# Copying each chunk's embeddings on ScalarE instead of VectorE

**Trace summary.** One profiled execution on the slowest core, in us unless ns is written; L12 is line 12 of the kernel. 1 busy time (PEld: TensorE's weight loads), 2 busy tenths in 40 slices (PEclk: granted clock), 3 DMA queues, 4 the chain that ended last, 5 costly groups with the idle time before them and its releaser, 6 DMA issues.

```text
span 2573.9 us, 45887 instructions
## 1 busy us (share of the span) xinstructions
PE 2398.4 (93%) x11792; PEld 2078.6 (81%) x11792; DVE 2017.5 (78%) x5521; ACT 538.5 (21%) x1188; POOL 1416.7 (55%) x1015
## 2 busy tenths in 40 slices
PE   0699999999999999999999799999999999999999
PEld 0588888888888888888888688888888888888885
DVE  4388888888788888888788888878877888888784
ACT  4222222222222222222222311111111111111111
POOL 6377766777657777556665544344434444344430
PEclk9999999999999999999999899999999999999999
DMA  6343333333333333333334521222122212221210
GB/s 175 70 88 72 72 72 78 72 73 72 77 77 73 72 72 72 77 72 72 73 79 104 150 50 40 46 49 49 40 46 49 49 41 45 49 49 42 44 37 0
DMA packets 422061, 169.76 MB, mean 66 GB/s; under 512 B 145922, under 2 KB 421392, under 8 KB 422009
## 3 DMA queue, kind: packets, MB, share of 16 engines
q1 hardware_dynamic: 417017, 167.96, 29.1%
q0 software_dynamic: 4992, 1.29, 0.6%
HBM read 149.95 MB, written 19.17 MB: 66 GB/s over the span
## 4 chain that ended last, share of the span: by engine, by line
PE 85%; issue 7%; DVE 4%; POOL 3%; DMA 1%; DVEq 0%; ACT 0%; SPq 0%; ACTq 0%; POOLq 0%
PE y_ps L1009 17%; PE y_ps L1012 16%; PE y_ps L1010 16%; PE y_ps L1011 16%; PE zo_ps L996 10%; PE zo_ps L997 5%; PE z_ps L985 4%; DVE acc L860 3%; POOL area L529 2%; PE z_ps L986 2%; POOL po_lo L324 0%; DVE w_st L311 0%; POOL area L320 0%; PE xa_ps L973 0%; DVE x L838 0%
## 5 line engine op out<-in xcount | busy, mean ns | idle before, releaser
L860 DVE SCALAR_TENSOR_TENSOR acc<-y_ps,x,acc 128x200 f32<-128x200 f32 x4736 | 1647.8, 416 | 427.3 <-PE y_ps L1012 404.2
L1009 PE MATMUL y_ps<-w_hi,hT 128*128 128x500 f32 (+1 forms) x2048 | 806.5, 394 | 88.2 <-DVE acc L860 82.7
L1010 PE MATMUL y_ps<-w_hi,hT 128*128 128x500 f32 (+1 forms) x2048 | 787.3, 384 | 0.0
L1012 PE MATMUL y_ps<-w_st,hT 126*128 126x500 f32 (+1 forms) x2048 | 786.7, 384 | 0.0
L1011 PE MATMUL y_ps<-w_lo,hT 128*128 128x500 f32 (+1 forms) x2048 | 785.9, 384 | 0.0
L1009 PEld LDWEIGHTS y_ps<-w_hi,hT 128*128 128x128 f32 x2048 | 389.7, 190 | 171.7 <-DVE acc L860 102.3
L535 POOL TENSOR_TENSOR hT<-h_raw,hT 128x128 fp32r<-128x128 f32 x128 | 59.3, 464 | 827.0 <-ACT hT L696 827.0
L1011 PEld LDWEIGHTS y_ps<-w_lo,hT 128*128 128x128 f32 x2048 | 385.7, 188 | 70.9
L1012 PEld LDWEIGHTS y_ps<-w_st,hT 126*128 126x128 f32 x2048 | 386.1, 189 | 69.7
L1010 PEld LDWEIGHTS y_ps<-w_hi,hT 128*128 128x128 f32 x2048 | 390.3, 191 | 58.1
L324 POOL TENSOR_TENSOR po_lo<-area,po_hi 117x1280 fp32r<-117x1280 f32 x127 | 379.8, 2990 | 27.3 <-ACT po_hi L704 26.7
(11 more groups left out here) (89 smaller groups left out, 1396.7 us busy)
## 6 DMA issues: line engine op xcount, KB each, us to landing
area<-z_turned SPq DMA_DIRECT2D x384, 195.0 KB
area<-x_turned SPq DMA_DIRECT2D x64, 409.5 KB
z_turned<-z_turn SPq DMA_DIRECT2D x512, 28.0 KB, 1.6
h_raw<-z_turned SPq DMA_DIRECT2D x128, 64.0 KB
h_raw<-z_turned SPq DMA_DIRECT2D x384, 21.0 KB
area<-w_dram SPq DMA_DIRECT2D x38, 200.0 KB
near_out<-x_turned SPq DMA_DIRECT2D x128, 58.5 KB
area<-w_dram SPq DMA_DIRECT2D x114, 65.6 KB
```

The lines of the kernel that those rows point to most:

```text
L860: nc.vector.scalar_tensor_tensor(out=to, in0=part, scalar=scale, in1=to if f >= 2 else zo_sb[:, u, f * O:(f + 1) * O], op0=ALU.mult, op1=A ...
L1009: nc.tensor.matmul(y, hT[:, u, 0, :], w_hi[:, cols], start=True, stop=False)
L1010: nc.tensor.matmul(y, hT[:, u, 1, :], w_hi[:, cols], start=False, stop=False)
L1012: nc.tensor.matmul(y, hT[0:RS, u, 2, :], w_st[0:RS, cols], start=False, stop=True).then_inc(y_done, 1)
```

**Starting point.**

| | before |
|---|---|
| time, median of 3 runs | 2576.32 us (2576.06 to 2579.57) |
| the profiled execution | 2575.68 us, span 2573.9 us |
| TensorE matmul busy | 2398.4 us (93%) |
| VectorE busy | 2017.5 us (78%) |
| GpSimd busy | 1416.7 us (55%) |
| ScalarE busy | 538.5 us (21%) |
| chain that ended last | PE 85%, issue 7%, DVE 4%, POOL 3% |

**Reference program.**

```python
x0 = x; h = x; xs = []                      # x: (512, 39, 16), the gathered rows
for W, b in ((W0, b0), (W1, b1), (W2, b2)):  # W0: (200, 39, 39); W1, W2: (200, 39, 200)
    z = jnp.einsum('bfd,bgd,ofg->bod', x0, h, W) + b[None, :, None]
    h = jax.nn.relu(z)
    xs.append(h)
z = jnp.sum(jnp.concatenate(xs, axis=1), axis=2)      # (512, 600)
h = jnp.concatenate([z, dense_ctx], axis=1)
h = jnp.maximum(h @ W_top1 + b_top1, 0.0)
h = jnp.maximum(h @ W_top2 + b_top2, 0.0)
y = h @ W_top3
```

**Change tried.** The copy `x0_all` to `x0` leaves VectorE's list (a `tensor_scalar` times 1.0) and enters ScalarE's (an `activation` with Copy), after the ReLU of the chunk before and ahead of the rounding of the next hidden state. In ScalarE's prologue, `take_chunk(4)` and `hidden_hi(0, 0)` go ahead of `take_z0(1)`, and `product_hi(2, 0)` ahead of `pairs_hi(0, 0)`. The diff, its core:

```diff
@@ -708,12 +708,17 @@
                 wait(act, z_done, n - 1)
                 nc.scalar.activation(zo_sb[:, u, :], zo_ps[:, 0:2 * O], ACT.Copy).then_inc(zo_copied, 1)
 
+            def take_x0(n, u, c):
+                wait(act, z_done, n - 1)
+                nc.scalar.activation(x0[:, u, :], x0_all[:, c, 0:F], ACT.Copy).then_inc(x0_ready, 1)
+
             def step1(c):
                 u = c % 2
                 if has(c + 4):
                     take_near(c + 4, u)
                 if c >= 1:
                     relu12(c - 1)
+                take_x0(c + 1, 1 - u, c + 1)
                 hidden_hi(c + 1, 1 - u)
                 pairs_hi(c + 1, 1 - u)
                 if has(c + 3):
@@ -727,6 +732,7 @@
 
             def step2(c, u):
                 relu12(NCH + c - 1)
+                take_x0(NCH + c + 1, 1 - u, c + 1)
                 hidden_hi(NCH + c + 1, 1 - u)
                 pairs_hi(NCH + c + 1, 1 - u)
                 take_zo(NCH + c + 1, 1 - u)
@@ -744,12 +750,13 @@
             take_chunk(3)
             product_hi(1, 1)
             take_near(3, 1)
+            take_x0(0, 0, 0)
+            take_chunk(4)
+            hidden_hi(0, 0)
             take_z0(1)
             relu0(1)
-            hidden_hi(0, 0)
+            product_hi(2, 0)
             pairs_hi(0, 0)
-            take_chunk(4)
-            product_hi(2, 0)
             take_z0(2)
             take_zo(0, 0)
             relu0(2)
@@ -758,6 +765,7 @@
                 step1(c)
 
             relu12(NCH - 3)
+            take_x0(NCH - 1, 1, NCH - 1)
             pairs_hi(NCH - 1, 1)
             hidden_hi(NCH - 1, 1)
             take_zo(NCH - 1, 1)
...
@@ -830,12 +841,6 @@
                 if not isinstance(i, int) or i >= 2:
                     dve.wait_ge(z1t_stored[u], uses(i, u, 64) - 64)
                 nc.vector.transpose(z1_turn[:, u, :], z1_pos[:]).then_inc(z1_turned, 1)
-
-            def take_x0(n, u, c):
-                wait(dve, z_done, n - 1)
-                if isinstance(n, int) and n < NCH:
-                    dve.wait_ge(x0_row, 2 * n + 1)
-                nc.vector.tensor_scalar(x0[:, u, :], x0_all[:, c, 0:F], 1.0, None, ALU.mult).then_inc(x0_ready, 1)
 
             def scale_unit(layer, n0, u0, order, pos, between):
                 second, k = order[pos]
@@ -886,19 +891,13 @@
                         z0_add(c + 3)
                     elif q == 8 and has(c + 3):
                         turn0(c + 3, 1 - u)
-                    if q == 12:
-                        take_x0(c + 1, 1 - u, c + 1)
                 for pos in range(NU):
                     scale_unit(1, c, u, ALONE, pos, between)
 
-            def step2(c, u, final=False):
+            def step2(c, u):
                 n = NCH + c
-
-                def between(q):
-                    if q == 12 and not final:
-                        take_x0(n + 1, 1 - u, c + 1)
                 for pos in range(NU):
-                    scale_unit(2, n, u, ALONE, pos, between)
+                    scale_unit(2, n, u, ALONE, pos, lambda q: None)
 
             def split_due(g):
                 return 18 + 3 * g // 2
@@ -931,7 +930,6 @@
             turn0(0, 0)
             dve.wait_ge(z0_mm, 1)
             rest0(dve, nc.vector, 1)
-            take_x0(0, 0, 0)
             z0_add(1)
             turn0(1, 1)
             product_out(dve, nc.vector, 0, 0)
@@ -946,24 +944,18 @@
             def between_closing(q):
                 if q == 3:
                     turn1(NCH - 3, 1)
-                if q == 6:
-                    take_x0(NCH - 1, 1, NCH - 1)
                 if q == 26:
                     turn1(NCH - 2, 0)
-                    take_x0(NCH, 0, 0)
 
             def between_opening(q):
                 if q == 3:
                     turn1(NCH - 1, 1)
-                    take_x0(NCH + 1, 1, 1)
-                if q == 27:
-                    take_x0(NCH + 2, 0, 2)
 
             pair_step(1, CLOSING, NCH - 2, 0, between_closing)
             pair_step(2, OPENING, NCH, 2 * NY, between_opening)
             over_pairs(dve, 2, NCH - 2, step2)
             step2(NCH - 2, 0)
-            step2(NCH - 1, 1, final=True)
+            step2(NCH - 1, 1)
 
         @block.tensor
         def _(pe):
```

More of the change, by code:

```diff
@@ L767, in _ @@
             relu12(NCH - 2)
+            take_x0(NCH, 0, 0)
             round_weights(1, NOG + 7, NOG + 10)
@@ L772, in _ @@
             relu12(NCH - 1)
+            take_x0(NCH + 1, 1, 1)
             hidden_hi(NCH + 1, 1)
@@ L777, in _ @@
             relu12(NCH)
+            take_x0(NCH + 2, 0, 2)
             hidden_hi(NCH + 2, 0)
```

**Effect.** Run time went down by 3.6%.

The kernel after takes 2484.58 us (median of 4 runs, 2484.35 to 2487.04) against 2576.61 us for the kernel before (a fourth run is added to the three of the table above): a ratio of 0.9643, 95% interval 0.9626 to 0.9659, or 92 us less. The span of the profiled execution is 2482.7 us, against 2573.9.

The account below looks back on a forecast made before the run. The prediction took TensorE, busy 93% of the span, as the bound. From 2576.3 us it took 67.6 of waits and 4 for the prologue and added 4 given back: 2509 us, range 2499 to 2526.

Parts of the forecast that it names:

- Main cause: Layer 1: VectorE's copy is shut out during GpSimd's product, costing TensorE about 1.2 us in about 57 steps.
- What a stop of TensorE costs: Layer 1, 150 to 1350 us: TensorE's 56 idle waits for VectorE, 67.6 us in all, go.
- About 4 us given back because GpSimd would end last: Steps falling from 20.3 to about 19.2 us: GpSimd, busy some 16, sometimes ends last; about 4 us return.
- The prologue at 4 us net: Prologue: earlier first hidden state and fourth window shrink waits of 2.67 and 2.36 us, worth an estimated 4 us.
- ScalarE carries the copy for nothing: ScalarE, busy 21% of the span: the copy takes about 0.25 us, ready a step before use; nothing added.
- layer 2 gains nothing: Layer 2: nothing is gained from moving the copy, as TensorE does not wait there.
- The contrary case: Outer pairs: ScalarE's copy is held or delays rounding, 2.9 us reaching TensorE in 64 steps; about 2685 us; slower: 0.02.

**Why the prediction was right or wrong.**

**Main cause: right.** The prediction said that VectorE's copy of a chunk's 39 embeddings was being held for as long as GpSimd's product ran, that this made VectorE late in emptying a bank of PSUM, and that TensorE, the bound, paid for it. That is where 83 of the 92 us came from. With the copy left on VectorE as the same instruction, but issued after half 0 of the chunk's 16 halves instead of half 12, where GpSimd's product is over, the kernel took 2494.07 us instead of 2575.81, and the copy 0.32 us on average instead of 2.39. With the copy at its old moment but written as a reduction over one element, it took 0.18 us beside a GpSimd product of 2.95 us, and the kernel 2494.64 us. Moving the copy to ScalarE alone gave 2492.88 us. All three ways out of the collision are worth 81 to 83 us. The multiply-adds were not held, as the prediction had it: in the kernel before, 829 of them ran wholly inside a product of GpSimd and took 0.416 us on average, as the others did.

The Trainium skill, page "SBUF — State Buffer", section "Who interferes with whom", states this rule: VectorE and GpSimd share one pair of SBUF ports as an exclusive lock, which a VectorE instruction takes in a two-port mode that `tensor_scalar` can enter and `tensor_reduce` on trn2 can't, and whoever comes second is blocked until the first is done. By that rule the copy waits out GpSimd's product (in the kernel before one copy ran from 603.75 to 606.63 and the product from 603.67 to 606.58, and each of the 57 held copies ends 0.04 or 0.05 us after its product: the trace agrees), the reduction does not (0.18 us: it agrees), and ScalarE's copy would not (in the kernel after one such copy began 0.58 us into a product of 3.08 us and took 0.22 us: it agrees). No run here shows the ports themselves, only who is held and for how long.

**What a stop of TensorE costs: wrong, and this is the step that took the time out of the range.** The prediction put the gain in layer 1 at the 67.6 us that TensorE stood idle there, waiting for VectorE. The steps of layer 1 got faster by 83.0 us: 58 of them (a step is the time from one chunk to the next), went from 20.74 us to 19.31. This step of the prediction alone was 15.4 us too small, and 2509 less 15.4 is already below the range's 2499. In the same 58 steps TensorE had 57 waits before, 68.4 us in all. The missing 14.6 us are in how the waits are counted. The timeline of TensorE before, around the stop that the prediction looked at:

```profile
604.82 0.34 PE L1011 MATMUL y_ps<-w_lo,hT 128*128 128x400 f32 x1
605.00 0.34 PE L1012 MATMUL y_ps<-w_st,hT 126*128 126x400 f32 x1
607.02 0.50 PE L1009 MATMUL y_ps<-w_hi,hT 128*128 128x500 f32 x1 [1.68 <-DVE acc L860]
607.35 0.39 PE L1010 MATMUL y_ps<-w_hi,hT 128*128 128x500 f32 x1
607.58 0.39 PE L1011 MATMUL y_ps<-w_lo,hT 128*128 128x500 f32 x1
```

Matmuls overlap: these are 0.34 us long but start every 0.18. Without the stop the next would have started at 605.18, so it came 1.84 us late, not 1.68, as the idle time is counted from the end of the last matmul at 605.34. The one after it started 0.33 us later where 0.23 is the pace: another 0.10. A stop of 1.68 us costs 1.94, 0.26 more. It is the same in all the steps with a wait but the last: each is longer than 19.31 by its wait and 0.24 to 0.28 us more. Times 57 waits that is 14.8 us, and 68.4 + 14.8 = 83.2 against 83.0 measured. The 0.26 us count as busy, not as idle. The windows of the 58 steps (stretch, length, busy us and count of TensorE, weight loads, VectorE, ScalarE, GpSimd, then clock, DMA share and GB/s), before:

```profile
163.96:1367.02 1203.06, 1134.63 (x5742) 990.59 (x5742) 977.95 (x2552) 289.97 (x688) 808.21 (x571) 1.00 0.34 73
```

and after:

```profile
157.73:1277.78 1120.05, 1120.05 (x5742) 994.56 (x5742) 853.90 (x2494) 297.10 (x747) 808.62 (x571) 1.00 0.37 79
```

With the same 5742 matmuls at the same clock TensorE is busy 14.6 us less, which is the part that the waits do not list.

**About 4 us given back because GpSimd would end last: wrong.** In the kernel after TensorE is busy 1050.00 of 1050 us from 150 to 1200, and its 58 steps take 19.20 to 19.32 us each; GpSimd was never what TensorE waited for there. Two readings behind the term were off: GpSimd is busy 13.9 us of a step, before and after (808 us in 58 steps), and not some 16, and a step before took 20.74 us and not 20.3.

**The prologue at 4 us net: right in kind, a little small.** With the prologue alone rearranged the kernel took 2567.78 us, 8.0 less (interval 5 to 13), and in the trace of the kernel after the first outer sums are copied 6.7 us earlier, the fourth 6.2. The wait for the first hidden state went from 2.7 us to 0.3, and the wait of 2.4 us for the embeddings of the next chunk that ScalarE rounds is gone.

**ScalarE carries the copy for nothing, and layer 2 gains nothing: right.** The copy takes 0.22 us on ScalarE, and a step of layer 2 is 17.15 us both before and after. In layer 2 none of the 60 copies on VectorE from 1500 us on met an instruction of GpSimd; they took 0.17 or 0.18 us and held nobody up.

The sum with the right sizes: 83.0 in the steps, 6.2 in the prologue, 0.3 from there to the last copy of the outer sums and 1.7 behind it; that is the 91.2 us between the two spans. Of the 24.4 us between the predicted 2509 and the measured 2484.6, 15.4 are the cost of the stops, 4 the time not given back, 2.5 the prologue and 1.7 the end; 0.8 is left.

The 1.7 us at the end are TensorE's clock, which the prediction did not have. In both kernels TensorE stands idle for 3.36 us ahead of the final perceptron. The windows just behind it (same columns as above), before:

```profile
2544.00:2546.00 2.00, 2.00 (x4) 0.76 (x3) 0.00 (x0) 0.00 (x0) 0.00 (x0) 0.50 0.00 0
```

and after:

```profile
2454.50:2456.50 2.00, 2.00 (x6) 0.95 (x5) 0.00 (x0) 0.00 (x0) 0.00 (x0) 1.00 0.00 0
```

The granted clock there was 0.50 before (1.2 GHz) and 1.00 after (2.4 GHz), and four matmuls started 0.85 us apart instead of 0.43. The profiled kernel with the new prologue alone had 1.00 there as well, and the three others with the old prologue 0.50. One profile of each kernel does not tell whether the prologue brings this about or chance, so these 1.7 us are not shown to belong to the change.

The contrary case, that ScalarE's copy would be held as well and the kernel would slow to 2685 us, did not come: the copy was not held even inside a product of GpSimd.

**What to carry to other kernels.**

A very short instruction whose duration is far above its size (here 39 columns in 2.4 us on average, 0.17 in another stage of the same kernel) may be held by something: compare its end with the end of what another engine is running. Three ways to free it were worth the same here: another moment, another form, another engine; the first two keep the engines' shares of the work as they are. When the gain of taking away stops of TensorE is estimated, use the starts of the matmuls around a stop instead of the idle time of the row: with about one short stop a step, the idle time came to 68.4 us where 83.0 were lost.

**What the runs showed that was not expected.**

The wait of TensorE follows the copy by a fixed amount. The timeline of the kernel before, one step on from each other, has these copies and products:

```profile
667.27 0.29 DVE L838 TENSOR_SCALAR x<-area 128x39 f32 x1
667.47 2.96 POOL L320 TENSOR_TENSOR area<-area,near_out 117x1280 f32<-117x1280 f32 x1
...
685.18 2.95 POOL L320 TENSOR_TENSOR area<-area,near_out 117x1280 f32<-117x1280 f32 x1
...
686.58 1.58 DVE L838 TENSOR_SCALAR x<-area 128x39 f32 x1
...
688.55 0.50 PE L1009 MATMUL y_ps<-w_hi,hT 128*128 128x500 f32 x1 [0.38 <-DVE acc L860]
```

In the first the copy began 0.20 us ahead of the product and took 0.29 us, as only the tail of GpSimd's instruction before (it ends at 667.52) was in its way; that step took 19.31 us, as the steps after do, and TensorE did not stop. In the second it began 1.40 us into the product, was held for the rest of it (both end near 688.15), and TensorE waited 0.38 us. Where the copy took 2.88 us, TensorE waited 1.68. In 56 of the 57 steps with a wait, it is the copy less 1.20 us. I read this as the room that the four banks give VectorE after half 12, so that a shorter copy costs nothing. The kernel with the new prologue alone bears it out: one of its copies after half 12 took 0.85 us and TensorE did not stop, and in 55 of its 56 steps with a wait the wait is again the copy less 1.20 us. With the copy moved to after half 0 it still met short work of GpSimd: of 55 copies, 28 took 0.17 or 0.18 us, 26 took 0.39 or 0.40 and one, held by a large product, 2.26, and TensorE had no wait between 150 and 1200 us. The 2.26 us cost nothing there, so the 1.20 us are the room at half 12 and not at every place of the chunk. The step with the wait of 0.38 us took 19.95 us, 0.64 over 19.31: the wait and the 0.26 us that a stop costs on top of it.

The pace is also more even than expected once the collision is gone: the 58 steps, 19.31 to 21.29 us long before, are 19.20 to 19.32 us long after.
